# Edge weights of a graph layer copied to a ring in SBUF, and deeper rings for products, matches, shifts and silu's output

**Profile.** How to read it: one execution, slowest core, us unless ns; L and a number is a source line. 1 busy time by engine, 2 the same in 40 slices (tenths; PEclk the granted TensorE clock), 3 DMA queues, 4 the chain that set the end, 5 groups by cost and what they waited for, 6 DMA issues and landing times.

```text
span 4844.6 us, 58263 instructions
## 1 busy us (share of the span) xinstructions
PE 4248.9 (88%) x15455; PEld 1700.7 (35%) x15455; DVE 2506.0 (52%) x7621; ACT 2006.4 (41%) x5178; POOL 2966.5 (61%) x3136
## 2 busy tenths in 40 slices
PE   8788888888888898889888888888888889888887
PEld 6233333333333333333333333333333333333333
DVE  4455555555555555555555555555555555555554
ACT  3344444444444444444444444444444444444443
POOL 1666666666666666666666666666666666666664
PEclk9999999999999999999999999999999999999998
DMA  6433333333333333333333333333333333333332
GB/s 198 139 100 104 101 104 101 104 101 104 100 104 101 105 101 105 100 104 104 102 104 101 104 101 104 101 104 103 105 101 104 101 104 101 104 100 104 101 104 80
DMA packets 395275, 510.13 MB, mean 105 GB/s; under 512 B 71267, under 2 KB 277808, under 8 KB 394580
## 3 DMA queue, kind: packets, MB, share of 16 engines
q0 software_dynamic: 150000, 256.20, 20.4%
q10 hardware_dynamic: 175802, 180.62, 11.9%
q1 hardware_dynamic: 69162, 69.75, 5.1%
HBM read 426.23 MB, written 80.06 MB: 105 GB/s over the span
## 4 chain that ended last, share of the span: by engine, by line
another core or an unknown queue 38%; ACT 22%; PE 17%; issue 11%; ACTq 10%; DMA 0%; SPq 0%; DVE 0%; DVEq 0%
ACT aggsb L714 14%; ACTq L733 7%; PE psg L1020 5%; PE psg L1022 4%; PE psw L1005 3%; ACT tsum L738 3%; PE pst_e L1012 2%; ACTq L721 2%; ACT hid L704 2%; ACT L759 1%; PE psx L1035 1%; PE psx L1044 1%; ACT L704 1%; ACT vec_s L755 1%
## 5 line engine op out<-in xcount | busy, mean ns | idle before, releaser
L665 POOL DMA_INDIRECT rows<-h_table,src_cols x3125 | 2965.0, 949 | 1832.4 <-issue 936.4
L532 DVE TENSOR_TENSOR prod<-psw,rows 128x384 f32<-128x384 f32 (+2 forms) x3128 | 1209.3, 448 | 792.8 <-PE psw L1005 383.3
L1005 PE MATMUL psw<-fc,hid 128*128 128x480 f32 x3128 | 1477.9, 595 | 6.6 <-issue 6.0
L714 ACT ACTIVATE aggsb<-psg 32x160 f32<-32x160 f32 x3128 | 917.8, 293 | 1238.7 <-remote 919.7
L1020 PE MATMUL psg<-tsum,shifts 128*128 128x448 f32 x1564 | 784.4, 584 | 486.5 <-ACT tsum L738 482.7
L1005 PEld LDWEIGHTS psw<-fc,hid 128*128 128x128 f32 x3128 | 534.6, 191 | 942.0 <-issue 892.2
L863 DVE TENSOR_TENSOR shifts<-shift,tile_offset 128x256 f32<-128x256 f32 x782 | 332.7, 425 | 925.4 <-remote 565.5
L1012 PE MATMUL pst_e<-prod,sel 128*32 128x448 f32 x6256 | 778.2, 570 | 2.1 <-DVE prod L543 1.9
L1022 PE MATMUL psg<-tsum,shifts 128*128 128x448 f32 x1562 | 758.3, 569 | 0.0
L1020 PEld LDWEIGHTS psg<-tsum,shifts 128*128 128x128 f32 x1564 | 246.8, 191 | 873.6 <-ACT tsum L738 788.9
L996 PE MATMUL psx<-es,fc 128*128 128x512 f32 x782 | 416.1, 614 | 73.1 <-issue 41.8
(11 more groups left out here) (142 smaller groups left out, 1523.2 us busy)
## 6 DMA issues: line engine op xcount, KB each, us to landing
es<-in_esP ACTq DMA_DIRECT2D x391, 256.0 KB
agg_table<-aggsb ACTq DMA_DIRECT2D x782, 80.0 KB
rows<-h_table,src_cols POOLq DMA_INDIRECT x3125
nag<-agg_table SPq DMA_DIRECT2D x96, 320.0 KB
h_table<-hrow ACTq DMA_DIRECT2D x24, 320.0 KB, 3.1
nxr<-in_x SPq DMA_DIRECT2D x96, 80.0 KB
out<-yn SPq DMA_DIRECT2D x95, 80.0 KB
xa<-in_xT SPq DMA_DIRECT2D x24, 256.0 KB, 2.5
```

What stands on the lines that cost most here:

```text
L532: return nc.vector.tensor_tensor(out, w_part, ev, ALU.mult)
L665: nc.gpsimd.indirect_dma_start(out=rows[:, u * QT + j, :], out_offset=None, in_=m.h, in_offset=bass.IndirectOffsetOnAxis(ap=m.src[:, t:t + ...
L714: ins = nc.scalar.activation(aggsb[r, b, :], picked(psg[r, :], k), ACT.Copy)
L1005: ins = nc.tensor.matmul(both[:, 0:256 + WN], hid[:, at:at + P], m.fc2[:], start=True, stop=True)
```

**Old kernel.**

| | before |
|---|---|
| time, median of 3 runs (lowest to highest) | 4842.81 us (4842.28 to 4849.87) |
| the profiled execution: its own time / its span | 4846.7 us / 4844.6 us |
| TensorE busy | 4248.9 us (88%) |
| VectorE busy | 2506.0 us (52%) |
| ScalarE busy | 2006.4 us (41%) |
| GpSimd busy | 2966.5 us (61%) |
| mean DMA rate | 105 GB/s |
| mean granted TensorE clock | 0.975 |

**Task.**

```python
hid = jax.nn.silu(edge_scalars @ fc_w1 * _inv(R))
w = hid @ fc_w2 * _inv(FC_HID)
w1, w2, w3, w4, w5 = jnp.split(w, [64, 128, 160, 192], axis=-1)
es, ev = h_s[edge_src], h_v[edge_src]
e0, e1 = edge_attr[:, :1], edge_attr[:, 1:4]
m_s1 = w1 * es * e0
m_s2 = w4 * jnp.einsum('eci,ei->ec', ev, e1) * _inv(3)
m_v1 = (w2 * es)[:, :, None] * e1[:, None, :]
m_v2 = w3[:, :, None] * ev * e0[:, :, None]
m_v3 = w5[:, :, None] * jnp.cross(ev, e1[:, None, :]) * _inv(2)
...
agg_s = jax.ops.segment_sum(mid_s, edge_dst, num_segments=n) * inv_nn
agg_v = jax.ops.segment_sum(mid_v, edge_dst, num_segments=n) * inv_nn
```

**Change tried.** ScalarE copies each quad's weights from PSUM to a ring of four in SBUF, and VectorE reads them there. TensorE makes the weights two quads ahead instead of one, and the hidden matmul and silu one pair further ahead, with silu's output in two places. Products, matches (`sel`) and shifts have four places in place of two, with the waits on them moved accordingly. Where node work shares the bank of the hidden sums, TensorE now waits for silu by name.

```diff
+WRING = 4
+PRING = 4
+SRING = 4
-        hid = sb("hid", [P, 2 * CH])
+        hid = sb("hid", [P, 2, 2 * CH])
+        wsb = sb("wsb", [P, WRING, QT, WN])
-        prod = sb("prod", [P, 2, QT, PW])
+        prod = sb("prod", [P, PRING, QT, PW])
-        sel = sb("sel", [P, 2, QT, K4, W8])
+        sel = sb("sel", [P, PRING, QT, K4, W8])
-        shifts = sb("shifts", [P, 2, 2, K4, W])
+        shifts = sb("shifts", [P, SRING, 2, K4, W])
...
                 if free:
-                    act.wait_ge(w_ready, 2 * r)
-                nc.scalar.activation(hid[:], psx[:], ACT.Silu, scale=HID ** -0.5).then_inc(hid_ready, 1)
+                    act.wait_ge(w_ready, 2 * (r - 1))
+                nc.scalar.activation(hid[:, r % 2, :], psx[:], ACT.Silu, scale=HID ** -0.5).then_inc(hid_ready, 1)
...
+            def copy_weights(q):
+
+                act.wait_ge(w_ready, q + 1)
+                if q >= WRING:
+                    act.wait_ge(prod_ready, q - WRING + 1)
+                nc.scalar.activation(wsb[:, q % WRING, :, :], psw[q % 2][:, :, 0:WN], ACT.Copy).then_inc(w_copied, 1)
...
-                    if b == 0 and not (rest and u == quads - 2):
-                        activate(i + 1, True, not (rest and u == quads - 4))
+                    if not (rest and u >= quads - 2):
+                        copy_weights(R * RING + u + 2)
+                    if b == 0 and not (rest and u >= quads - 4):
+                        activate(i + 2, True, not (rest and u == quads - 6))
...
                 activate(0, False, True)
+                copy_weights(0)
+                copy_weights(1)
+                activate(1, False, True)
...
-                if not first:
-                    dve.wait_ge(tiles_summed, q - 1)
+                if q >= PRING:
+                    dve.wait_ge(tiles_summed, q - PRING + 1)
...
-                dve.wait_ge(w_ready, q + 1)
+                dve.wait_ge(w_copied, q + 1)
                 dve.wait_ge(rows_loaded[u], 16 * (QT * I + tiles))
                 vec = rows[:, QT * u:QT * u + QT, :]
-                all_products(prod[:, b, :, :], psw[b], vec, QT).then_inc(prod_ready, 1)
-                if not first:
-                    dve.wait_ge(quad_summed, q - 1)
+                all_products(prod[:, q % PRING, :, :], wsb[:, q % WRING, :, :], vec, QT).then_inc(prod_ready, 1)
+                if q >= SRING:
+                    dve.wait_ge(quad_summed, q - SRING + 1)
...
             def weights(r, b):
 
+                q = 2 * r + b
+                if q >= 2:
+                    pe.wait_ge(w_copied, q - 1)
                 if b == 0:
                     pe.wait_ge(hid_ready, r + 1)
...
-                    if not (rest and u == quads - 1):
-                        weights(i + b, 1 - b)
-                    if b == 0 and not (rest and u == quads - 2):
+                    if not (rest and u >= quads - 2):
+                        weights(i + 1, b)
+                    if b == 0 and not (rest and u >= quads - 4):
                         if gating and u in (0, 2):
                             pe.wait_ge(n_freed, 3 * R - (6 if u else 7))
                         if turning and u == 6:
                             pe.wait_ge(n_freed, 3 * R - 5)
-                        hidden(i + 1)
+                        hidden(i + 2)
+                    if b == 1 and (gating and u == 1 or turning and u >= 5):
+                        pe.wait_ge(hid_ready, min(i + 3, QUADS // 2))
```

More of the change, by code:

```diff
@@ L473, in edge_block @@
         w_ready = sem("w_ready")
+        w_copied = sem("w_copied")
         loads_seen = sem("loads_seen")
@@ L811, in _ @@
                     act.wait_ge(g_hid, t + 1)
-                    nc.scalar.activation(hid[0:S, 0:P], psx[0:S, 0:P], ACT.Silu,
+                    nc.scalar.activation(hid[0:S, 0, 0:P], psx[0:S, 0:P], ACT.Silu,
                                          scale=HID ** -0.5).then_inc(g_act, 1)
@@ L839, in window_hits, with products @@
                     m.local[:, tiles].unsqueeze(2).to_broadcast([P, 2 * QT, W8]), ALU.is_equal).then_inc(hot_ready, 1)
-            def products(I, u, first, tiles=QT):
+            def products(I, u, tiles=QT):
                 q = I * RING + u
                 b = u % 2
-                if not first:
-                    dve.wait_ge(tiles_summed, q - 1)
+                if q >= PRING:
+                    dve.wait_ge(tiles_summed, q - PRING + 1)
                 if b == 0:
@@ L851, in products @@
                 nc.vector.tensor_tensor(
-                    sel[:, b, :, :, :], hot[:, u // 2 % 2, QT * b:QT * b + QT, :].unsqueeze(2).to_broadcast([P, QT, K4, W8]),
+                    sel[:, q % PRING, :, :, :], hot[:, u // 2 % 2, QT * b:QT * b + QT, :].unsqueeze(2).to_broadcast([P, QT, K4, W8]),
                     m.e4[:, ds(q * QT, QT), :].unsqueeze(3).to_broadcast([P, QT, K4, W8]), ALU.mult)
@@ L856, in products @@
                     dve.wait_ge(pad_cleared, 1)
-                dve.wait_ge(w_ready, q + 1)
+                dve.wait_ge(w_copied, q + 1)
                 dve.wait_ge(rows_loaded[u], 16 * (QT * I + tiles))
                 vec = rows[:, QT * u:QT * u + QT, :]
-                all_products(prod[:, b, :, :], psw[b], vec, QT).then_inc(prod_ready, 1)
-                if not first:
-                    dve.wait_ge(quad_summed, q - 1)
+                all_products(prod[:, q % PRING, :, :], wsb[:, q % WRING, :, :], vec, QT).then_inc(prod_ready, 1)
+                if q >= SRING:
+                    dve.wait_ge(quad_summed, q - SRING + 1)
                 nc.vector.tensor_tensor(
-                    shifts[:, b, :, :, :].rearrange("p h k n -> p h (k n)"),
+                    shifts[:, q % SRING, :, :, :].rearrange("p h k n -> p h (k n)"),
                     m.shift[:].rearrange("p k n -> p (k n)").unsqueeze(1).to_broadcast([P, 2, P]),
@@ L918, in round_of @@
                 for u in range(quads):
-                    products(R, u, first and u < 2, LAST_REAL if quads < RING and u == quads - 1 else QT)
+                    products(R, u, LAST_REAL if quads < RING and u == quads - 1 else QT)
                     if finishing and u == 2:
@@ L1004, in weights @@
                     at = CH * b + P * c
-                    ins = nc.tensor.matmul(both[:, 0:256 + WN], hid[:, at:at + P], m.fc2[:], start=True, stop=True)
+                    ins = nc.tensor.matmul(both[:, 0:256 + WN], hid[:, r % 2, at:at + P], m.fc2[:], start=True, stop=True)
                 ins.then_inc(w_ready, 1)
@@ L1011, in sum_tiles @@
                 for j in range(QT):
-                    ins = nc.tensor.matmul(pst[b][W * j:W * j + W, 0:PW], sel[:, b, j, :, :], prod[:, b, j, :],
+                    ins = nc.tensor.matmul(pst[b][W * j:W * j + W, 0:PW], sel[:, q % PRING, j, :, :], prod[:, q % PRING, j, :],
                                            start=True, stop=True, tile_position=(0, W * j))
@@ L1019, in combine @@
                 pe.wait_ge(shifts_ready, q + 1)
-                ins = nc.tensor.matmul(psg[:, 0:PW], shifts[:, b, 0, :, :], tsum[:, b, :], start=True, stop=not before)
+                ins = nc.tensor.matmul(psg[:, 0:PW], shifts[:, q % SRING, 0, :, :], tsum[:, b, :], start=True, stop=not before)
                 if before:
-                    ins = nc.tensor.matmul(psg[:, 0:PW], shifts[:, b, 1, :, :], tsum[:, 1 - b, :], start=False, stop=True)
+                    ins = nc.tensor.matmul(psg[:, 0:PW], shifts[:, q % SRING, 1, :, :], tsum[:, 1 - b, :], start=False, stop=True)
                 ins.then_inc(quad_summed, 1)
@@ L1075, in _ @@
                 weights(0, 0)
+                weights(0, 1)
+                hidden(1)
                 round_of(0, RING, True, False, False)
@@ L1095, in _ @@
                         pe.wait_ge(g_act, t + 1)
-                        nc.tensor.matmul(psw[0][:, 0, 0:WN], hid[0:S, 0:P], m.fc2[0:S, 0:WN], start=True, stop=True).then_inc(g_w, 1)
+                        nc.tensor.matmul(psw[0][:, 0, 0:WN], hid[0:S, 0, 0:P], m.fc2[0:S, 0:WN], start=True, stop=True).then_inc(g_w, 1)
                         pe.wait_ge(g_prod, t + 1)
```

**Effect.** Slower: a run takes 3.6% more time than it did.

The changed kernel takes 5029.16 us in the median (4987.38 to 5076.48, 10 runs) against 4847.71 us (4842.28 to 4852.79, 10 runs) for the kernel before: 1.0358 of its time, with a 95% interval from 1.0324 to 1.0391; that ratio leaves out one run in the slow state, of 5076.48 us. The profiled execution took 5055.74 us, with a span of 5053.6 us and a mean granted clock of 0.951. I had forecast 4863 us and a range up to 4980 us.

What follows compares the result with a forecast made beforehand. The prediction took TensorE to bound the loop, with ScalarE pacing it. From 4843 us it added 40 for the copy and took off 20 for the hidden matmul's wait, giving 4863 us, between 4790 and 4980.

Steps and rivals of the forecast that it cites:

- Step 1: In the loop, TensorE, 88% busy, is the bound; its largest idle time, 486.5 us, is 482.7 for ScalarE's tile-sum copy.
- Step 2: VectorE waits 792.8 us for weights and rows, but TensorE almost never waits for VectorE, so earlier products buy little.
- Step 3: Working two pairs ahead returns 20 us of TensorE's 73.1 us wait before the hidden matmul.
- Step 4: ScalarE's added weight copy takes 0.92 us per quad, 720 us of work, and costs 40 us over 391 pairs.

**Why the prediction was wrong.**

**The main cause.** The changed kernel is 3.6% slower because VectorE's products now take both inputs from SBUF, and GpSimd's gathers (one per tile of 128 edges, which fetch the source rows) are slowed by them. With the products alone put back on PSUM, and the copy, the new order and the deeper rings all kept, the kernel took 0.9968 of the time before. That one operand's place is worth 1.0358 / 0.9968 = 1.039. With only that operand moved, in the kernel before and with no copy at all, the time was 1.058. The gathers took 949 ns before, 1020 ns changed, 953 ns with PSUM put back. The same move is not dear everywhere: with the copy put alone into the kernel before, in the old order and with the old depths, gathers took 997 ns and the time was 1.0016 of before. So the loss needs more than slow gathers, as said at the end of this part.

The Trainium skill says, in "SBUF — State Buffer", section "Who interferes with whom", that a VectorE instruction with two SBUF inputs contends with a GpSimd instruction that reads SBUF, as the second input comes through a shared read interface. The trace agrees in kind: gathers that ran 0.9 us or more beside a product went from 0.949 to 1.165 us, those beside none stayed at 0.949 us. A gather reads its indices from SBUF. What counted in the traces is the gather's start: none of the 57 whose first 0.2 us were free, and which ran beside a product later, took over 1 us.

**Step 1: "TensorE bounds the loop, and ScalarE paces it".** This is the step that failed. The 486.5 us that TensorE waited for ScalarE's copy of the tile sums were real, but ScalarE was itself waiting, for signals of TensorE that came 3.51 us after the recorded end, in the median of the even quads. With half of the gathers left out, those signals came at once and the kernel took 0.837 of its time, with TensorE 99% busy. The gathers, by their issue or by their traffic, paced the loop, and the profile had said so: the aggregate copy's idle time of 1238.7 us was marked "remote" for 919.7 us, a releaser that the profile can't name. I quoted that number as ScalarE's spare room.

**Step 2: products made earlier buy little.** Right. With the products on PSUM, all the earlier and deeper work together gave 0.3% (4804.62 us against 4817.30).

**Step 3: 20 us from the hidden matmul's wait.** The wait fell by 49 us (73.1 to 24.1). The sign was right and the size too small; it was lost in the rest.

**Step 4: the copy, 0.92 us each, 40 us on the path.** The size of one was right (0.915 us). The 40 us were not there: without the copy, and with products on PSUM, the kernel took 0.9968 of the time before, with the copy also 0.9968.

**The term that was missing.** The sum priced the work that the diff adds, and not what the moved operand does to a third engine. The missing 166 us (5029 - 4863) are mostly that. They don't come as a steady tax: the typical pair of quads takes 11.83 us against 11.91. They come as dry spells, 39 gaps of TensorE over 3 us with 215 us in them, where there were none.

**What is shown and what is not.** Shown: slow gathers go with the operand's place in SBUF, and every kernel with dry spells of over 50 us in sum has it. Shown by undoing it: with this order and these depths, that place costs the 3.6%. Shown too: slow gathers alone are not enough. With the copy put alone into the kernel before, gathers took 997 ns and the time was 1.0016 (0.9996 to 1.0036); with GpSimd's wait put before every quad of the changed kernel, gathers took 1016 ns and the time was 1.0012 (0.9999 to 1.0026), while the same edit in the kernel before gave 1.0022. What goes with the loss is GpSimd working through sixteen gathers without a wait. There were 27 such runs in the changed kernel, 57 with only the operand moved to a constant tile (1.058), and 42 with GpSimd's wait loosened (1.063); there were 13 with the copy alone (1.0016), and none in the kernel before, with the products back on PSUM or with a wait before every quad (58 runs of twelve there, and no gap over 4.4 us). This is a count, and not a cause shown by itself: only 16 of the 27 are followed by a dry spell, and 23 of the 39 dry spells follow runs of eight. Argued only: that a longer run holds a signal that TensorE itself needs through ScalarE, and that a wait per quad helps by cutting such runs short. Open: by what path gathers delay TensorE's signals, and why the operand's move costs 5.8% with a constant tile and nothing with the copy alone.

**What to carry to other kernels.**

Before an operand is moved from PSUM to SBUF to free PSUM earlier, look at who else works at that time: a VectorE instruction with two SBUF inputs is not the same neighbour for GpSimd's gathers as one with a PSUM input, though its own duration hardly differs (448 and 454 ns). Look at gathers that start beside it. If an engine's largest wait is for a releaser that the profile can't name, find out what it is before calling the engine's idle time spare. Two engines that wake within 0.01 us of one another, as ScalarE and VectorE do here, point to a signal that both wait for. And where a gathering engine goes in runs behind a wait, a run with half of the gathers left out tells whether the gathers, or their traffic, pace the kernel.

**What the runs showed that I had not expected.**

Signals of TensorE come late around the runs of gathers: 3.51 us in the median for an even quad's combine, and 549 of 588 late ones came 1.75 to 2.5 us after a run's last gather; with half of the gathers none was over 2 us late. In the changed kernel the even quads' copies are less late (1.64 us in the median), but those of odd quads, at most 0.70 us late before, are up to 11.9 us late. TensorE's records don't show it, since they end at the modelled time.

Kernels whose gathers are equally slow (997 to 1026 ns) took from 1.001 to 1.063 of the time before. Times of the changed kernel also scatter more: nine of ten lie between 4987 and 5044 us and one is 5076 us, where the kernel before stays within 4842 to 4853 us.
